# A macaron block with a gated linear attention: the value projection by seven half-size products from the fourth group of 512 tokens on

### What is the reference?

```python
def _ffn(x, weight):
    alpha = jnp.maximum(jnp.mean(jnp.abs(weight)), EPS)
    w_q = ste_quantize(weight, alpha, -1.0, 1.0)
    beta = jnp.maximum(jnp.max(jnp.abs(x), axis=-1, keepdims=True) / 127.0, EPS)
    x_q = ste_quantize(x, beta, -127.0, 127.0)
    return jnp.einsum('bsi,oi->bso', x_q, w_q) * alpha * beta

def _attn(x, Wq, Wk, Wv, Wg, Wo, gamma, beta):
    q = (x @ Wq.T).reshape(b, l, H, K) * K ** (-0.5)
    k = (x @ Wk.T).reshape(b, l, H, K)
    v = (x @ Wv.T).reshape(b, l, H, V)
    g = jax.nn.log_sigmoid(x @ Wg.T).reshape(b, l, H, K)
    y, _ = _gla_recurrence(q, k, v, g)      # S = S * exp(g) + k v^T;  y = q S
    return _layernorm(y.reshape(b, l, d), gamma, beta) @ Wo.T

x = x + 0.5 * _ffn(_layernorm(x), weight)
x = x + _attn(_layernorm(x), Wq, Wk, Wv, Wg, Wo, gamma, beta)
x = x + 0.5 * _ffn(_layernorm(x), weight)
```

### What does the change do?

From the fourth group of 512 tokens on (g = 3 to 7, five stages) V runs through `strassen`. The weight differences are made once, at 16-bit precision, in eight pieces on VectorE during P4 and P5 of the second group, and kept in DRAM (`s_vt`). The operand sums are made on VectorE after the scales of P4's output, into SBUF that the heads use at other times; the normalised operand is now float16 instead of bfloat16. A V stage reads eight blocks (14 MB) instead of four (8 MB). ScalarE copies some groups out to SBUF, VectorE adds others to them (`take_value`), with quantisation and `ahead` placed between these.

```diff
+    FIRST = min(1, NSL - 1)
+    VALUES = FIRST + 2
...
+    s_vt = nc.dram_tensor("s_vt", [2, 128, NB * 1024], BF16, kind="Internal").ap()
...
-        add_phase(("V", g + 1), range(4))
+        add_phase(("V", g + 1), range(8 if g + 1 >= VALUES else 4))
...
+        if kind == "V":
+            return g >= VALUES
         return (kind == "P1" and g > FIRST) or (kind == "P5" and g >= FIRST and g != NSL - 2)
...
+        sums = nc.alloc_sbuf_tensor_at("sums", [128, 8192], F16, offset=kt_at)
...
+        def summed_x(i):
+            return sums[:, i * 2048:(i + 1) * 2048].rearrange("p (i s) -> p i s", s=256)
+
+        def operand(kind, g, m, p):
 
             cs = slice(p * 128, (p + 1) * 128)
+            if kind == "L" and OPERAND[m][0] == "S":
+                return summed_x(int(OPERAND[m][1]) - 1)[:, :, cs]
             return {"A11": quarter(g, 0, 0), "A12": quarter(g, 0, 1), "A22": quarter(g, 1, 1), "S3": quarter(g, 1, 0),
                     "S1": summed(0), "S2": summed(1), "S4": summed(2)}[OPERAND[m]][:, :, cs]
...
-            on_act = phase[0] == "V" or (phase[0] == "H" and k % 3 == 0)
+            if phase[0] == "V" and seven(phase):
+                on_act = product(k)[1] in (0, 2, 3, 6)
+            else:
+                on_act = phase[0] == "V" or (phase[0] == "H" and k % 3 == 0)
...
-                        if not seven((kind, g)):
+                        if kind == "V" and seven((kind, g)):
+                            q, part = b // 4, b % 4
+                            if part in (1, 2):
+                                for i in range(2):
+                                    e.wait_ge(*TW[i].of("V", q, 2 + i))
+                            source = (s_v[q], s_vt[q][:, 8192:16384], s_vt[q][:, 0:8192], s_v[q + 2][:, 4096:8192])[part]
+                            e.dma_start(out=buf(n)[:, 0:4096 if part == 3 else 8192], in_=source
+                                        ).then_inc(*RL[place(n)].up(n, by=16))
+                        elif not seven((kind, g)):
...
+                    if g == FIRST + 2:
+                        for n in aside:
+                            e.wait_ge(*WB[place(n)].of(n))
+                        term_back(0)
+                        term_back(1)
...
+                    block = BLOCK[m] % 2 if phase[0] == "V" else BLOCK[m]
+                    if p == 0 and (m in (0, 4) or (phase[0] == "V" and m in (2, 6))):
...
+                if kind == "L":
+                    s1, s2, s3, s4 = (summed_x(i) for i in range(4))
+                    out, a, b, op = {"S1": (s1, quarter(g, 1, 0), quarter(g, 1, 1), ALU.add),
+                                     "S3": (s3, quarter(g, 0, 0), quarter(g, 1, 0), ALU.subtract),
+                                     "S2": (s2, s1, quarter(g, 0, 0), ALU.subtract),
+                                     "S4": (s4, quarter(g, 0, 1), s2, ALU.subtract)}[name]
...
+            def term_sum(j):
+
+                b11, b21, b12, b22 = (term[j % 2][:, c * 1024:(c + 1) * 1024] for c in range(4))
+                e.wait_ge(*TL[j % 2].of("V", j))
+                for name, out, a, b in (("VT1", b11, b12, b11), ("VT3", b12, b22, b12), ("VT2", b22, b22, b11),
+                                        ("VT4", b21, b21, b22)):
+                    e.wait_ge(*VD.own())
+                    e.tensor_tensor(out, a, b, ALU.subtract).then_inc(*VD.up(name, j))
+
+            def take_value(g, k):
+
+                q, m, p = product(k)
+                t, b = tile_of(k)
+                phase = "V", g
+                e.wait_ge(*TD.of("fat", phase, k))
+                e.wait_ge(*SD.of("ev", phase, k - {1: 2, 4: 2, 5: 6}[m]))
+                e.tensor_tensor(vy[:, t * D + b * 512:t * D + (b + 1) * 512], bank(phase, k),
+                                slot((0, 0, 0, 0, 2, 0)[m] + p), ALU.add).then_inc(*VD.up("ev", phase, k))
...
+                if seven(("V", g)):
+                    e.wait_ge(*TD.of("fat", ("V", g), 27))
+                    for i in range(2):
+                        e.memset(kt[i][:].rearrange("p (t a c) -> p t a c", a=4, c=64)[:, :, 1:3, :], 0.0
+                                 ).then_inc(*VD.up())
...
+                    if g == FIRST and k in TERMS:
+                        term_sum(TERMS.index(k))
...
+                late_tile = seven(("V", g + 1))
+                if late_tile and k == 1:
+                    e.wait_ge(*XE[3].of(g + 2))
+                    raw_moments(xe(3), 3)
+                if late_tile and k == 3:
+                    raw_maxima(xe(3), 3)
+                if late_tile and k == 4:
+                    raw_minima(xe(3), 3)
+                if k == (5 if late_tile else 2):
                     finish("A", g + 2)
+                if g == FIRST and k in TERMS2:
+                    term_sum(4 + TERMS2.index(k))
...
-                quantise("C", g, range(TPS))
+                if seven(("V", g + 1)):
+                    more = g + 2 < NSL
+                    for name in ("S1", "S2", "S3", "S4"):
+                        operand_sum("L", g + 1, name)
+                    quantise("C", g, (0, 1))
+                    for k in (2, 3):
+                        take_value(g + 1, k)
+                    quantise("C", g, (2, 3))
+                    if more:
+                        ahead(g + 2, (0,))
+                    for k in (8, 9, 10, 11):
+                        take_value(g + 1, k)
+                    if more:
+                        ahead(g + 2, (1,))
+                    for k in (16, 17):
+                        take_value(g + 1, k)
+                    if more:
+                        ahead(g + 2, (2,))
+                    for k in (22, 23, 24, 25):
+                        take_value(g + 1, k)
+                else:
+                    quantise("C", g, range(TPS))
                 if g + 2 < NSL:
-                    ahead(g + 2)
+                    if not seven(("V", g + 1)):
+                        ahead(g + 2)
...
+            def partial_values(g):
+
+                phase = "V", g
+                for k in range(28):
+                    q, m, p = product(k)
+                    if m in (1, 4, 5):
+                        continue
+                    e.wait_ge(*TD.of("fat", phase, k))
+                    if m == 6:
+                        t, b = tile_of(k)
+                        e.copy(vy[:, t * D + b * 512:t * D + (b + 1) * 512], bank(phase, k)
+                               ).then_inc(*SD.up("ev", phase, k))
+                        continue
+                    if m == 2:
+                        e.wait_ge(*VD.of("ev", phase, k - 2))
+                    elif q == 1:
+                        e.wait_ge(*VD.of("ev", phase, 14 + p - {0: 4, 3: 6}[m]))
+                    e.copy(slot(2 * (m == 3) + p), bank(phase, k)).then_inc(*SD.up("ev", phase, k))
```

More of the change, by code:

```diff
@@ L106, in emit @@
     PLAIN = {"V": (dwv, s_v), "H": (dwh, s_h), "P4": (dwo, s_o)}
-    FIRST = min(1, NSL - 1)
     def seven(phase):
         kind, g = phase
+        if kind == "V":
+            return g >= VALUES
         return (kind == "P1" and g > FIRST) or (kind == "P5" and g >= FIRST and g != NSL - 2)
@@ L158, in kept_at @@
             return unit_of[("H", late(b)), b]
+        if kind == "V" and seven((kind, g)):
+            b = b // 4 + (2 if b % 4 == 3 else 0)
         return unit_of[(kind if kind in PLAIN else "P1", 0), b]
@@ L187, in unit_at @@
             q, m, _ = product(k)
-            return unit_of[phase, 2 * q + (m >= 4)]
+            return unit_of[phase, 4 * q + m // 2 if phase[0] == "V" else 2 * q + (m >= 4)]
         return unit_of[phase, col(phase, k)]
@@ L260, in emit @@
         Asb = sb("Asb", 8 * 512, BF16, 2)
+        kt_at = top
         kt = [sb(f"kt{i}", 1024, BF16, 2) for i in range(2)]
@@ L269, in emit @@
         E2 = sb("E2", SLAB, BF16, 2)
+        top += 512
         top = max(top, stage_at + 3 * 32768)
@@ L315, in emit @@
         tern8 = [nc.alloc_sbuf_tensor_at(f"tern{i}", [128, 8192], F8, offset=at) for i, at in enumerate((asb_at, qt_at))]
+        term = [nc.alloc_sbuf_tensor_at(f"term{i}", [128, 4096], BF16, offset=at) for i, at in enumerate((asb_at, qt_at))]
+        sums = nc.alloc_sbuf_tensor_at("sums", [128, 8192], F16, offset=kt_at)
+        assert top >= kt_at + 16384
         xT = [xT0, xT1]
@@ L374, in summed @@
             return nb[:].bitcast(F16)[:, i * 2048:(i + 1) * 2048].rearrange("p (i s) -> p i s", s=256)
-        def operand(g, m, p):
+        def summed_x(i):
+            return sums[:, i * 2048:(i + 1) * 2048].rearrange("p (i s) -> p i s", s=256)
+        def operand(kind, g, m, p):
             cs = slice(p * 128, (p + 1) * 128)
+            if kind == "L" and OPERAND[m][0] == "S":
+                return summed_x(int(OPERAND[m][1]) - 1)[:, :, cs]
             return {"A11": quarter(g, 0, 0), "A12": quarter(g, 0, 1), "A22": quarter(g, 1, 1), "S3": quarter(g, 1, 0),
@@ L435, in emit @@
         SUMS = (2, 4, 6, 8, 10, 12, 14, 15)
+        TERMS = (4, 6, 12, 15)
```

(73 more changed lines are left out.)

### What does the profiler show before the change?

How to read it: one execution, slowest core, us unless ns; L and a number is a source line. 1 busy time by engine, 2 the same in 40 slices (tenths; PEclk the granted TensorE clock), 3 DMA queues, 4 the chain that set the end, 5 groups by cost and what they waited for, 6 DMA issues and landing times.

```text
span 3315.9 us, 48115 instructions; the slowest of 8 cores (3286.7 to 3315.9 us)
## 1 busy us (share of the span) xinstructions
PE 3187.0 (96%) x16994; PEld 1524.3 (46%) x16994; DVE 2227.5 (67%) x3999; ACT 717.9 (22%) x1290; POOL 57.7 (2%) x108
## 2 busy tenths in 40 slices
PE   1999999988999999999999999999999999999999
PEld 1444544444444454445544444444544445444544
DVE  6647667565884678757786578846787477826655
ACT  5423321022200222112221223002221122212210
POOL 0000000000000000000000000000000000000000
PEclk9999999998999999999999999999999999999999
DMA  8999689799777778576486766766676764755443
GB/s 282 199 223 204 146 192 275 203 177 172 218 210 207 195 220 220 176 215 187 145 244 187 205 175 181 219 203 190 170 211 184 223 183 160 203 158 162 132 164 135
DMA packets 347643, 643.02 MB, mean 194 GB/s; under 512 B 277664, under 2 KB 277696, under 8 KB 305936
## 3 DMA queue, kind: packets, MB, share of 16 engines
q1 hardware_dynamic: 332576, 546.36, 54.8%
q0 software_dynamic: 14832, 93.58, 16.7%
HBM read 573.82 MB, written 83.89 MB: 198 GB/s over the span
## 4 chain that ended last, share of the span: by engine, by line
PE 85%; DMA 7%; DVE 4%; issue 2%; SPq 1%; ACT 1%; DVEq 0%; ACTq 0%; POOLq 0%
PE pj L848 36%; PE pj L719 31%; PE pj L771 11%; PE pT L771 3%; DMA ring<-wh 2%; DMA kdT<-kd 2%; DVE bnL L998 1%; DMA ring<-wo 1%; SPq L483 1%; DMA fw<-fw 1%; PE pP L822 1%; PE pY L832 1%; PE pA L801 1%; PE pY L835 1%; DMA s_h<-ring 1%
## 5 line engine op out<-in xcount | busy, mean ns | idle before, releaser
L848 PE MATMUL pj<-xT,ring 128*128 128x512 bf16 x6144 | 1365.7, 380 | 9.4 <-DMA ring<-wh 8.9
L719 PE MATMUL pj<-ring,xT 128*128 128x512 bf16 (+1 forms) x4864 | 1060.4, 380 | 10.1 <-DMA ring<-wo 2.7
L848 PEld LDWEIGHTS pj<-xT,ring 128*128 128x128 bf16 x6144 | 590.0, 98 | 689.3 <-issue 16.1
L719 PEld LDWEIGHTS pj<-ring,xT 128*128 128x128 bf16 (+1 forms) x4864 | 474.9, 98 | 579.3 <-issue 16.7
L1041 DVE TENSOR_TENSOR_SCAN Cs<-rest_s,lsg 128x512 f32<-128x512 bf16 x128 | 156.6, 1224 | 311.7 <-ACT lsg L1430 311.4
L771 PE MATMUL pj<-ring,xT 128*128 128x512 fp8e4 x1152 | 263.3, 379 | 1.0 <-DVE res L1197 0.9
L1427 ACT ACTIVATE lsg<-pj 128x512 f32<-128x512 f32 x128 | 76.5, 597 | 686.3 <-PE pj L848 683.4
L771 PE MATMUL pj<-ring,nb 128*128 128x512 fp8e4 x864 | 198.3, 379 | 4.8 <-DVE ost L1204 4.2
L771 PEld LDWEIGHTS pj<-ring,xT 128*128 128x128 f16 x1152 | 111.0, 98 | 134.3 <-issue 5.7
L1418 ACT CAST vy<-pY 128x512 bf16<-128x512 f32 x128 | 75.0, 586 | 443.5 <-PE pY L835 418.1
L1082 DVE TENSOR_TENSOR qt<-pj,E 128x512 bf16<-128x512 f32 x128 | 88.5, 691 | 109.3 <-PE pj L848 109.2
(11 more groups left out here) (164 smaller groups left out, 2750.5 us busy)
## 6 DMA issues: line engine op xcount, KB each, us to landing
ring<-s_h SPq DMA_DIRECT2D x102, 1536.0 KB, 8.0
ring<-s_v SPq DMA_DIRECT2D x28, 2048.0 KB, 8.4
ring<-s_o SPq DMA_DIRECT2D x28, 2048.0 KB, 10.6
ring<-s_t SPq DMA_DIRECT2D x48, 1024.0 KB, 7.0
ring<-wh POOLq DMA_DIRECT2D x26, 1536.0 KB, 20.2
ring<-s_f SPq DMA_DIRECT2D x36, 1024.0 KB, 5.1
s_h<-ring SPq DMA_DIRECT2D x16, 1536.0 KB, 16.9
out<-ost SPq DMA_DIRECT2D x92, 256.0 KB, 5.2
```

The source lines that it names most:

```text
L719: return e.matmul(bank(phase, k), xt[:, ic * SLAB + t * 128:ic * SLAB + (t + 1) * 128], buf(n)[:, ic * 512:(ic + 1) * 512], start=ic == 0, ...
L848: mm = e.matmul(bank(phase, 3 * h + j), buf(n)[:, ic * 384 + j * 128:ic * 384 + (j + 1) * 128], xt[:, ic * SLAB:(ic + 1) * SLAB], start=ic ...
```

### What were the times without the change?

| | |
|---|---|
| timed runs (2) | 3395.79 and 3857.75 us, median 3626.77 |
| profiled execution | 3317.54 us, span 3315.9 us (slowest of 8 cores; the fastest 3286.7) |
| PE busy | 3187.0 us, 96% of the span |
| DVE busy | 2227.5 us, 67% |
| ACT busy | 717.9 us, 22% |
| DMA | 643.02 MB, mean 194 GB/s |
| granted TensorE clock, this core | 0.992 |
| chain of waits, by engine | PE 85%, DMA 7%, DVE 4%, issue 2% |

### Faster or slower?

The edit cost 2.4% of the run time.

The change made the kernel slower: 3384.71 us (median of 11 runs) and a ratio to the kernel before of 1.0243, 95% interval 1.0187 to 1.0299. The interval leaves no doubt that it is slower, but it does not settle whether by more than 2%. Some runs of a kernel fall in a slower state with a lower granted clock, as the two timed runs before (3395.79 and 3857.75 us) did, and the ratio compares only runs outside it, which for the kernel before took 3300.16 to 3333.32 us. The profiled execution took 3393.01 us against 3317.54, 75.5 us more.

The account below looks back on a forecast made before the run. TensorE was taken to bound the kernel. Each value stage gains 6.9 - 5.9 = 1.0 us, 5 us in all, about cancelled by making the differences once: 3315 us against 3317.5 profiled, range 3285 to 3385.

Parts of the forecast that it names:

- The ceiling: Five value stages go from 256 products to 224: 32 fewer, 6.9 us each stage, 34.6 us in all.
- VectorE's part: In each value stage TensorE loses 1.9, 3.0 and 1.0 us to VectorE at groups 4, 6 and 12.
- The blocks are asked for 10 to 12 us ahead, so little waiting: Value stages: a 2 MB block, used up in 6.9 us, lands in 8.1 but is requested early; little waiting expected.
- Making the differences once costs some microseconds at most: Beside products in the second group, making the weight differences costs some microseconds at most, about cancelling the 5 us gained.
- strongest way to the other side: Loads queued with the transposes land late twice per value stage by 5 us: ten waits, 50 us, 3365 us.

### Why was the prediction wrong?

The forecast was no change, 3315 us in a range of 3285 to 3385; the change made the kernel slower, by a ratio of 1.0243 (1.0187 to 1.0299). The forecast had three terms: what is saved, what VectorE takes back in each value stage, and two costs taken as small (late weight blocks, and making the weight differences once). The first was right, the second right in its places and its sum, and the two small ones were wrong.

**The ceiling: right.** Five stages have 32 products fewer, 6.9 us each. No stage lasted less than that allows.

**VectorE's part: right within 0.6 us at each place.** The forecast was that the sums come only after the output projection's last scales, and that a bank is emptied only behind the quantisation, 5.9 us a stage in all. A value stage has 28 groups of eight matmuls, counted from 0. Start of a group after the start of the stage, in us; the measured columns are means over six cores and five stages:

| group | predicted | after | with half of each value block loaded |
|---|---|---|---|
| 4 | 8.8 | 9.4 | 9.4 |
| 6 | 15.3 | 15.5 | 15.5 |
| 12 | 26.7 | 26.6 | 26.3 |
| 14 | 30.2 | 32.5 | 29.8 |
| 18 | 37.1 | 42.2 | 36.7 |
| 22 | 44.0 | 50.8 | 43.6 |
| end | 54.3 | 61.5 | 54.0 |

With the bytes of the blocks halved the stage has the predicted length to 0.3 us. The waits themselves, before groups 4, 6 and 12, were 2.4, 1.4 and 0.2 us, where the forecast had 1.9, 3.0 and 1.0. The other 1.6 us of the 5.6 taken back (means) are matmuls at the lower clock, which the sum did not have. That it came out so near is not all luck, as VectorE fixes when group 6 can start. On core 5 the eight matmuls of group 4 took 2.99 us, behind a gap of 2.5, and the wait before group 6 was 0.8; with the first transpose moved behind a load the gap was the same, the eight took 1.89 us and the wait 2.5. Group 6 began at 15.6 us both times.

**"The blocks are asked for 10 to 12 us ahead, so little waiting": wrong, 7.5 us a stage, 37.5 us in all.** This step set a block's 8.1 us to landing, taken from a stage with 8 MB of weights, against the time between asking and need. The landing time was nearly right; the time of asking was not. Blocks five to seven of a stage landed in 9.2, 9.7 and 8.3 us (medians), but were asked for only 7.2, 4.8 and 1.7 us before the forecast needed them, and 3.6, 5.7 and 9.8 us after groups 8, 12 and 14 had begun, by when their places in the ring are free. The requests don't follow TensorE alone. SyncE issues loads and transposes in one order; on core 5 it stood 13.6 us at the transpose of a tile that VectorE had yet to quantise, while the DMA engines stood idle for 6.5 us. From there on they were 96% busy, and each transpose held the queue for 5 to 9 us before the next load could be asked for. The stage now needs 49.1 us of the DMA engines' time (packet times summed over the 16 engines, median; 46 to 53) where it needed 34.0 before, so little room was left.

TensorE waited 2.3, 2.2 and 1.2 us before groups 14, 18 and 22 for their blocks (means over cores and stages), 5.8 of the 7.5 us; the rest is mostly matmuls at the lower clock. Four observations bear on the cause. Loading half of each block removed these waits (stage 61.4 to 53.9 us), but also let the queue go on sooner. Putting the first transpose behind the fourth block's load, with no byte less, took the stage to 58.0 us and the first of these waits from 2.3 to 0.1 us. Making the sums earlier, so that tile and transpose come earlier, also gave 58.0. With the last four blocks asked for on ScalarE's queue one stage in which loads and transposes did not slow each other took 55.9 us, with all bytes and all transposes and 0.5 us of waiting for weights. So asking too late, with the engines nearly full, is what made the blocks late, and the bytes alone do not force the waits. How the 7.5 us divide between the two is not measured: in most stages of that last kernel loads and transposes slowed each other, and a stage took 79.9 us. The prediction had named late loads as its strongest way to the other side, with ten waits of 5 us and 3365 us; what came were fifteen waits of 1.9 us on average, with the lower clock behind them.

**"Making the differences once costs some microseconds at most": wrong, 38.8 us.** It was sized as traffic that runs beside the products. With the whole making left out, four stages of the second and third group went from 376.6 back to 337.8 us, exactly as before the change. With the pieces still read and written but VectorE's sums and waits left out they took 358.0: 20.2 us are the traffic, which delays TensorE's own blocks (a wait of 6.2 us for one of them), and 18.6 us are VectorE's sums and its waits for the pieces. The four stages took up to 383.1 us in other kernels that keep this part, so the second share may be as much as 25 us. The sum of a piece stands in the middle of the work that empties TensorE's banks. In the kernel without the sums a piece took 11 to 12 us to be read and 16 to 18 to be written, through two buffers in turn; in the changed kernel VectorE stood still for 37 us in all on the slowest core, and TensorE behind it for up to 9.6 us at a time there, up to 12.6 on other cores.

So the main cause of the slower kernel is data that comes late while the DMA engines are nearly full, in two places: 37.5 us of late weight blocks in the five value stages (DMA engines 96% busy in the later part of a stage), and 38.8 us for making the differences (93% busy), about half of that through VectorE's sums and waits for pieces. Against 34.6 us of products saved stand these 76 us and the 5.5 us that VectorE takes back in each stage (53.9 with half of each block, less the 48.4 us of its products), 27.5 in five. That is 69 us more, where the profiled executions differ by 75.5.

### What carries over to other kernels?

When a change trades products for bytes, add up the DMA engines' busy time in the new, shorter stage: 34 us of work in 55 left room, while 49 us of work fitted into 55.9 only in one stage, where the last four blocks were asked for early. Then walk the queue's own program and ask when each load can really be asked for, not only how long it takes to land: a wait for another engine ahead of a load turns that engine's lateness into idle DMA, and a transpose ahead of it holds it back. Work done once is not free because it is done once; an operation that waits for a transfer, placed among those that empty the banks, stops TensorE for as long as the transfer is late.

### What did the runs show of the hardware?

Transposes and plain loads in flight from two queues mostly slowed each other far beyond sharing. Where the last four blocks of a value stage were asked for on ScalarE's queue, the 8448 small packets of the fifth group's four transposes on core 0 kept the 16 engines busy for 30.1 us (sum of their times over 16), where it was 11.9 us with all in one queue, and 2 MB blocks took 27.9 us to land (median of two). Over 30 stages of six cores it was 26 us or more in 27, 16.1 in one, and 10.8 and 12.0 in two; what sets these apart is not known. The Trainium skill, "DMA: Bandwidth & Descriptors", Rules for kernel authors, says that spreading transfers over the issuing engines adds no bandwidth, as they share the same 16 DMA engines. The run agrees: even in its best stage the engines worked 49.1 us, as much as with one queue, and most stages show a loss (stage 61.4 to 79.9 us). The same section's "A transpose next to ordinary DMAs needs nothing" stands in a row on silent corruption and is about safety; in time it cost much here.

Transposes are also dearer per byte than loads: in a value stage of the kernel before, 2.10 MB of them took 12.1 us of the engines (median over six cores and five stages; 11.0 to 15.3) and 7.91 MB of the rest 22.4, so 0.17 against 0.35 MB per us. The Trainium skill, "Advanced Engine Details and Errata", X-Bar Transpose (TRN2), has "TRN2 transpose DMAs are as fast as regular DMAs"; for these tiles of 128 x 2048 at 2 bytes the measurement decides otherwise.

The clock does not fall after every gap of this size. Behind the same gap of 2.48 us on core 5 the next eight matmuls took 2.99 us in the changed kernel and 1.89 us in the kernel with the first transpose moved.
